# Attention steps of an eight-batch layer: inverse spreading on ScalarE, turned probabilities copied in halves, key slots one at a time, dummy transposes ahead of the expert tiles

### What does this kernel compute?

```python
# x [8, 128, 128], float32; H = 16 heads of 8, low-rank scores of rank 32, E = 8 experts, hidden 256, top 2
h = einsum('bsd,bdh->bsh', x, cond_W[cat]) + cond_b[cat][:, None, :]
q, k, v = heads(h @ Wq.T + bq), heads(h @ Wk.T + bk), heads(h @ Wv.T + bv)
q_lr, k_lr = einsum('bhtd,hdr->bhtr', q, Wq_lsr), einsum('bhtd,hdr->bhtr', k, Wk_lsr)
attn = softmax(where(causal_mask, -inf, q_lr @ k_lr.T / sqrt(32)))      # per batch and head, 128 x 128
x = x + merge(attn @ v) @ Wo.T + bo
du = zX * lap_along_channels(x) + zY * lap_along_tokens(x) + zR * x * (1 - x)
top_vals, top_idx = top_k(du @ Wg, 2); weights = softmax(top_vals)
out = x + sum over the 2 chosen experts of weight * ((silu(du @ W1[e]) * (du @ W2[e])) @ W3[e])
```

### Which lines change?

ScalarE makes all eight spreads of inverses, between its first and second four exponentials of a step; GpSimd and VectorE make none. Turned probabilities are copied in two halves of 512 columns with a semaphore each, and TensorE turns the first four blocks of the next step once the first half is copied. VectorE copies the first half always and the second half unless the step is 6, 8, 10, 12 or 15, where ScalarE does. ScalarE's two slots of the late keys are written ahead of steps 3 and 4 rather than together ahead of step 2; the late value projection moves from step 4 to step 6. VectorE's half of the diffusion that needs no Laplacian is a function of its own, and at the end it comes before `norm_y`. TensorE gets 25 transposes of the identity into an unused stretch of a score bank between the end of attention and the second tile, and the output projection of the last pair is put ahead of the turn of pair 2.

```diff
+        def second_half_by_act(n):
+            return n == STEPS - 1 or (n % 2 == 0 and 6 <= n < STEPS - 2)
...
 @block.gpsimd
-            spread_inverses(0)
             split_w12(2)
             add_output_bias(1)
-            spread_inverses(1)
             split_w12(3)
-            spread_inverses(2)
             channel_terms(0)
             repeat_du(0)
-            spread_inverses(3)
             carry_gates(0)
-            spread_inverses(4)
             channel_terms(1)
             send_tokens(0)
-            spread_inverses(5)
             repeat_du(1)
-            spread_inverses(6)
             carry_gates(1)
             send_tokens(1)
...
 @block.scalar
+            def spread_inverses(b):
+                act.wait_ge(inv_done, b + 1)
+                if b >= 2:
+                    act.wait_ge(invT_mm, b // 2)
+                nc.scalar.activation(inv_rep[:, b % 2, :].rearrange("i (h d) -> i h d", d=DH),
+                                     inv_sum[:, b, :].rearrange("i (h a) -> i h a", a=1).to_broadcast([T, H, DH]), ACT.Copy)\
+                    .then_inc(inv_spread, 1)
+
+            def copy_probsT_half(n):
+
+                act.wait_ge(pT_done, 2 * n + 2)
+                act.wait_ge(av_done, n - 1)
+                nc.scalar.activation(probsT[:, n % 2, QC:2 * QC, :],
+                                     ps_t[:, 512:1024].rearrange("j (c i) -> j c i", c=QC), ACT.Copy).then_inc(pT_cp[1], 1)
...
-                if n == 2:
-                    slots(1)
-                if n == 4:
-                    copy_v(1)
+                if n in (3, 4):
+                    late_slot(n - 1)
                 if n == 5:
                     copy_invT(0)
+                if n == 6:
+                    copy_v(1)
...
-                exps(n, 0, 2 * QC)
+                exps(n, 0, QC)
+                if n % 4 == 3:
+                    spread_inverses((n - 3) // 2)
+                if n % 4 == 0 and n >= 4:
+                    spread_inverses((n - 4) // 2 + 1)
+                if n >= 2 and second_half_by_act(n - 2):
+                    copy_probsT_half(n - 2)
+                exps(n, QC, 2 * QC)
+            spread_inverses(B - 1)
+            copy_probsT_half(STEPS - 1)
...
 @block.vector
+                if m >= 2:
+                    copy_probsT_half(m - 2, 0)
+                    if not second_half_by_act(m - 2):
+                        copy_probsT_half(m - 2, 1)
+                if m == STEPS - 1:
+                    tabulate_experts(0)
                 if m == STEPS:
-                    tabulate_experts(0)
-                if 2 <= m:
-                    copy_probsT(m - 2)
-                if m == STEPS:
+                    invert_sums(B - 1)
                     tabulate_rows(0)
-                    invert_sums(B - 1)
-                    spread_inverses(B - 1)
...
+            diffuse_along(2)
+            norm_y(3)
             diffuse(2)
-            norm_y(3)
...
 @block.tensor
-                for i in range(2 * QC):
-                    last = nc.tensor.transpose(ps_t[:, T * i:T * i + T], probs[:, n % 3, i, :], ident[:, :])
-                last.then_inc(pT_done, 1)
+                for i in range(2):
+                    if n:
+                        pe.wait_ge(pT_cp[i], n)
+                    for c in range(QC * i, QC * i + QC):
+                        last = nc.tensor.transpose(ps_t[:, T * c:T * c + T], probs[:, n % 3, c, :], ident[:, :])
+                    last.then_inc(pT_done, 1)
...
+            late_bank = ps_s[1][:, 768:1024]
...
             transpose_inverses(3)
+            keep_busy(3, late_bank)
             weigh_values(STEPS - 1)
+            keep_busy(4, late_bank)
+            project_out(3)
             transpose_du(2)
-            project_out(3)
+            experts[0] = load_expert(0)
+            keep_busy(8, late_bank)
             score_experts(2)
-            experts[0] = load_expert(0)
+            keep_busy(6, late_bank)
             turn_x(0)
+            keep_busy(4, late_bank)
             laplace_tokens(3)
             expert_up(0, experts[0])
```

More of the change, by code:

```diff
@@ L265, in adaln_attention_reaction_moe @@
         pT_done = sem("pT_done")
-        pT_cp = sem("pT_cp")
+        pT_cp = [sem("pT_cp0"), sem("pT_cp1")]
         av_done = sem("av_done")
@@ L521, in split_w12 @@
                                    ALU.subtract).then_inc(lo_done, 1)
[L523 to L529, removed]
             def channel_terms(p):
@@ L637, in copy_q, with slots, late_slot @@
                                      bias=bq_slot[:, 0:1]).then_inc(q_cp, 1)
[L639 to L647, removed]
+            def slots():
+                act.wait_ge(k_mm, 2)
+                for i in range(QC):
+                    last = nc.scalar.activation(k_slot[:, 2:HALF, i, :], ps_t[:, 0:256].rearrange("h (b t) -> h b t", t=T),
                                                 ACT.Identity, bias=bk_slot[:, i:i + 1], scale=slot_rows[:, i:i + 1])
                 last.then_inc(k_high, 1)
+            def late_slot(i):
+                act.wait_ge(k_low, 2)
+                nc.scalar.activation(k_slot[:, HALF:B, i, :], ps_u[:, :].rearrange("h (b t) -> h b t", t=T),
+                                     ACT.Identity, bias=bk_slot[:, i:i + 1], scale=slot_rows[:, i:i + 1])\
+                    .then_inc(k_high, 1)
+            def spread_inverses(b):
[10 more added lines that the diff above has]
+                                     ps_t[:, 512:1024].rearrange("j (c i) -> j c i", c=QC), ACT.Copy).then_inc(pT_cp[1], 1)
             def copy_v(half):
@@ L665, in exps @@
                     if i == 0 and n >= 3:
-                        act.wait_ge(pT_done, n - 2)
+                        act.wait_ge(pT_done, 2 * (n - 2))
                     h = QC * (i % QC) + 2 * z + i // QC
@@ L740, in _ @@
             copy_q(0)
-            slots(0)
+            slots()
             copy_v(0)
@@ L786, in row_max, with copy_probsT_half @@
                     .then_inc(max_done, 1)
-            def copy_probsT(n):
-                dve.wait_ge(pT_done, n + 1)
+            def copy_probsT_half(n, i):
+                dve.wait_ge(pT_done, 2 * n + 1 + i)
                 if n >= 2:
                     dve.wait_ge(av_done, n - 1)
-                nc.vector.tensor_copy(probsT[:, n % 2, :, :], ps_t[:, :].rearrange("j (c i) -> j c i", c=2 * QC))\
-                    .then_inc(pT_cp, 1)
+                nc.vector.tensor_copy(probsT[:, n % 2, QC * i:QC * i + QC, :],
+                                      ps_t[:, 512 * i:512 * i + 512].rearrange("j (c i) -> j c i", c=QC)).then_inc(pT_cp[i], 1)
             def slots(half):
@@ L814, in invert_sums @@
                 nc.vector.reciprocal(inv_sum[:, b, :], row_sum[:, b, :]).then_inc(inv_done, 1)
[L816 to L821, removed]
             def norm_y(p):
@@ L835, in first_residual, with diffuse_along @@
                                         xbo_all[:, 2 * p:2 * p + 2, :], ALU.add).then_inc(x1_done, 1)
-            def diffuse(p):
+            def diffuse_along(p):
                 dve.wait_ge(side_done, p + 1)
@@ L844, in diffuse @@
                 last.then_inc(dup_done, 1)
+            def diffuse(p):
                 dve.wait_ge(lap_done, p + 1)
@@ L1031, in _ @@
                 if m % 4 == 0 and 8 <= m < STEPS:
+                    diffuse_along((m - 8) // 4)
                     diffuse((m - 8) // 4)
+                if m >= 2:
[4 more added lines that the diff above has]
+                    tabulate_experts(0)
                 if m == STEPS:
-                    tabulate_experts(0)
-                if 2 <= m:
-                    copy_probsT(m - 2)
-                if m == STEPS:
+                    invert_sums(B - 1)
                     tabulate_rows(0)
-                    invert_sums(B - 1)
-                    spread_inverses(B - 1)
                 if m % 4 == 2:
                     invert_sums((m - 2) // 2)
+            diffuse_along(2)
+            norm_y(3)
             diffuse(2)
-            norm_y(3)
             first_residual(3)
@@ L1051, in _ @@
             find_places(2)
+            diffuse_along(3)
             diffuse(3)
@@ L1103, in project_v @@
                 if half:
-                    pe.wait_ge(k_low, 2)
-                    pe.wait_ge(k_high, 2)
+                    pe.wait_ge(pair_cp, invT_copied(0))
                 for b in range(HALF):
@@ L1115, in scores @@
                     pe.wait_ge(k_low, n // (2 * HALF) + 1)
-                if n in (HALF, 2 * HALF):
-                    pe.wait_ge(k_high, n // HALF)
+                if n == HALF:
+                    pe.wait_ge(k_high, 1)
+                if n == 2 * HALF:
+                    pe.wait_ge(k_high, 3)
                 if n == 1:
@@ L1139, in transpose_probs @@
                     pe.wait_ge(k_high, 1)
-                else:
-                    pe.wait_ge(pT_cp, n)
-                for i in range(2 * QC):
```

(28 more changed lines are left out.)

### What does the profiler show before the change?

The page is one execution under the profiler, slowest core; times in us unless marked ns, Lnnn a source line. Parts: engine busy times, 40 slices in busy tenths (PEclk is TensorE's granted clock), DMA queues, the critical chain, the costliest instruction groups (busy, mean ns, idle before and its releaser), DMA issues.

```text
span 158.2 us, 3739 instructions
## 1 busy us (share of the span) xinstructions
PE 129.7 (82%) x1055; PEld 88.4 (56%) x1055; DVE 104.4 (66%) x264; ACT 92.1 (58%) x379; POOL 94.4 (60%) x149
## 2 busy tenths in 40 slices
PE   5689997769999999599866799979999999998100
PEld 5576444425655655365544568857676786766100
DVE  5946689464969996779994757695565645675003
ACT  0415898978869796588501243757675676855100
POOL 7998999998051028701775264477777765557400
PEclk9999999999999999999999557999999999999655
DMA  3749999970000000100112244112343351113142
GB/s 90 201 110 331 224 368 424 410 323 9 2 4 2 0 4 17 51 0 4 36 34 60 65 81 104 35 55 81 105 115 107 100 182 35 54 36 99 50 133 66
DMA packets 15301, 16.64 MB, mean 105 GB/s; under 512 B 2226, under 2 KB 13746, under 8 KB 15026
## 3 DMA queue, kind: packets, MB, share of 16 engines
q1 hardware_dynamic: 11538, 12.43, 24.8%
q0 software_dynamic: 1792, 3.15, 7.0%
q10 hardware_dynamic: 1952, 0.82, 1.8%
HBM read 7.65 MB, written 8.75 MB: 104 GB/s over the span
## 4 chain that ended last, share of the span: by engine, by line
PE 40%; POOL 27%; issue 11%; DVE 8%; DMA 7%; ACT 3%; POOLq 0%; SPq 0%; ACTq 0%; DVEq 0%
PE ps_t L1269 10%; PE ps_s L1248 5%; POOL w_lo L520 4%; POOL sorted_du L570 4%; PE ps_s L1250 4%; PE ps_s L1249 4%; PE ps_s L1131 3%; PE ps_t L1143 3%; POOL fill L478 3%; DVE duT_lo L929 3%; DMA fill<-sorted_du 2%; DMA w_nat<-y_lines 2%; POOL w_hi L518 2%; PE ps_m L1157 2%; ACT duT_hi L706 2%
## 5 line engine op out<-in xcount | busy, mean ns | idle before, releaser
L669 ACT ACTIVATE probs<-ps_s,neg_max 128x128 f32<-128x128 f32 x128 | 44.9, 383 | 6.2 <-DVE neg_max L784 6.1
L578 POOL DMA_INDIRECT y_lines<-w_nat,fill x30 | 29.0, 967 | 14.4 <-ACT w_nat L728 10.7
L669 ACT ACTIVATION_READ_ACCUMULATOR probs<-ps_s,neg_max 128x1 f32 x128 | 28.6, 223 | 0.0
L784 DVE TENSOR_REDUCE neg_max<-ps_s 128x4 f32<-128x512 f32 x32 | 20.7, 683 | 9.5 <-PE ps_s L1131 9.4
L1269 PE MATMUL ps_t<-w_sb,hiddenT 128*128 x120 | 21.1, 299 | 1.6 <-ACT hiddenT L720 1.2
L792 DVE COPY probsT<-ps_t 128x1024 f32<-128x1024 f32 x16 | 19.5, 1218 | 4.0 <-PE ps_t L1143 4.0
L934 DVE SCALAR_TENSOR_TENSOR cond_w_sb<-cond_w_sb,ps_s 128x256 f32<-128x256 f32 x30 | 12.6, 419 | 14.5 <-ACT cond_w_sb L713 14.4
L1269 PEld LDWEIGHTS ps_t<-w_sb,hiddenT 128*128 128x128 f32 x120 | 16.5, 195 | 10.0 <-issue 9.5
L570 POOL DMA_INDIRECT sorted_du<-pay,place_i x16 | 15.7, 982 | 8.8 <-issue 7.2
L713 ACT ACTIVATE cond_w_sb<-ps_s 128x256 f32<-128x256 f32 x30 | 11.5, 383 | 13.5 <-PE ps_s L1250 13.0
L1143 PE MATMUL ps_t<-ident,probs 128*128 128x128 f32 x128 | 17.0, 276 | 1.7 <-DVE probsT L792 1.6
(11 more groups left out here) (221 smaller groups left out, 241.5 us busy)
## 6 DMA issues: line engine op xcount, KB each, us to landing
sorted_du<-fill SPq DMA_DIRECT2D x2, 2535.0 KB, 13.7
w_nat<-in_L_ffn_W_dram SPq DMA_DIRECT2D x2, 1024.0 KB, 8.5
fill<-sorted_du SPq DMA_DIRECT2D x30, 65.0 KB, 2.0
w_nat<-y_lines SPq DMA_DIRECT2D x3, 256.0 KB, 3.2
x_nat<-in_x_dram SPq DMA_DIRECT2D x2, 256.0 KB, 3.7
y_lines<-w_nat,fill POOLq DMA_INDIRECT x30, 2.3
cond_w_sb<-in_L_cond_W_dram SPq DMA_DIRECT2D x6, 64.0 KB, 2.7
out_dram<-x_nat SPq DMA_DIRECT2D x3, 128.0 KB, 2.1
```

What stands on the lines that cost most here:

```text
L578: pool.indirect_dma_start(out=y_lines[s], out_offset=bass.IndirectOffsetOnAxis(ap=x_tile(t)[:, D:D + 1].bitcast(I32), axis=0), in_=y_tile[ ...
L669: last = nc.scalar.activation(probs[:, n % 3, i, :], ps_s[z][:, T * i:T * i + T], ACT.Exp, bias=neg_max[:, z, i:i + 1], accum_out=row_sum[ ...
L784: nc.vector.tensor_reduce(neg_max[:, n % 2, QC * i:QC * i + QC], s_bank(n, i).rearrange("i (c j) -> i c j", c=QC), AX, ALU.max, negate=True)\
```

### How fast was the old version?

| quantity | value |
|---|---|
| median of 3 runs (lowest to highest) | 159.56 us (159.08 to 159.67) |
| the profiled execution: time, span | 159.94 us, 158.2 us |
| busy over the span: PE, DVE, ACT, POOL | 129.7, 104.4, 92.1, 94.4 us |
| 20 to 36 us: PE, DVE, ACT, POOL busy | 12.10, 11.13, 13.86, 15.70 us of 16.00 |
| 36 to 52 us: PE, DVE, ACT, POOL busy | 15.87, 12.37, 13.68, 6.27 us of 16.00 |
| 52 to 68 us: PE, DVE, ACT, POOL busy | 14.02, 12.59, 11.33, 7.57 us of 16.00 |
| 68 to 82 us: PE, DVE, ACT, POOL busy | 12.20, 13.30, 8.70, 6.62 us of 14.00 |
| copy of turned probabilities, 128x1024, DVE | 16 times, mean 1218 ns |
| spread of inverses, POOL | 7 times, mean 292 ns |

### What was predicted before the run?

The prediction took TensorE as the limit in mid-attention and the later tiles, with GpSimd's spreads stalling TensorE and ScalarE at both sides of mid-attention: 159.6 - 3.7 + 0.5 - 2.6 = 153.8 us, range 150.5 to 157.0 us.

### Did it help?

The kernel now needs 3.8% less time.

The change makes the kernel faster: 153.93 us against 159.62 us for the kernel before beside it (medians of four runs), a ratio of 0.9624 with a 95% interval of 0.9533 to 0.9715. The profiled execution of after took 152.48 us with a span of 150.7 us, the quickest of its runs (152.48 to 155.32); that of before took 159.94 us with a span of 158.2 us. The medians here are of all runs, while every ratio compares means of fast runs alone, without those more than 1.5% above the fastest of their kernel (here 165.97 us of before and 155.32 us of after). Each distance is that of one execution, with the falls of the clock that this execution happened to have.

A forecast was written before the change was run, and what follows sets the result against it.

The forecast's parts named there:

- step on the two waits: Attention, both sides of its middle: TensorE's waits of 1.75 and 1.66 us for GpSimd's spreads go, about 3 us.
- step on the sends: Pair 1's sends behind GpSimd's last spread: sorted tokens and first tile come 3 us earlier, counted once with attention's 3 us.
- term for halves and a relieved VectorE: Up to the first tile: copies in halves and VectorE's relief gain some 0.7 us more, making 3.7 us.
- term for what ScalarE pays: Attention: eight spreads and five copies cost ScalarE 6.0 us, of which 0.5 us in the first stage lengthens the path.
- clock term: Where the tiles begin: dummies restore full clock, 8.81 us of TensorE work becomes about 4.6, counted as 2.6 us gained.
- step that the tiles pass the gain on: The 47 us of tiles behind: TensorE-bound, 44.89 us busy; gains ahead reach the end, none are won in them.
- other side: Attention: ScalarE's 6.0 us hold back next scores, clock falls anyway, only 3.7 us gained: 161.9 us; slower by over 0.5%, 0.07.

### Why the total came out as forecast, and two of its terms did not

The forecast was 153.8 us, in a range of 150.5 to 157.0, and the kernel took 153.93 us. That it fell so near is in part luck. The forecast put 3.2 us on attention and the way to the first tile (3.7 gained, 0.5 paid); the two profiled executions show 5.3 us. It put 2.6 us on the clock where the tiles begin; they show 1.6 us there, and what the dummies bring is less. One term was 2.1 us too small, the other at least 1 us too large. These executions lie 7.5 us apart, the medians 5.7 us, as the profiled execution of the changed kernel was its quickest.

**The main cause is that the inverses are no longer spread on GpSimd, whose queue held them back behind other work.** The kernel before with that part of the change alone took 155.93 us against 160.25 us, a ratio of 0.9762 (0.9699 to 0.9825), where the whole change has 0.9624. The whole change with only that part undone lost all of its gain: 161.31 to 168.54 us in four runs, beside 158.65 to 164.65 us in 17 runs of the kernel before. In the kernel before, VectorE had the inverses of the second batch ready at 31.69 us,

```profile
31.45 0.24 DVE L814 RECIPROCAL inv_sum<-row_sum 128x16 f32<-128x16 f32 x1
```

and GpSimd spread them at 35.44 us. With the rest of the change in and the spreads back on GpSimd, it was 35.46 us, and TensorE waited 5.06 us for it.

**The step on the two waits was right in mechanism and near in size.** It said that TensorE's waits of 1.75 us and 1.66 us for GpSimd's spreads go, some 3 us. With the spreads alone moved, neither turn of inverses waited, and the way from the first scores to the last got 3.14 us shorter (57.44 to 54.30 us). In the whole change the first of the two waits is not gone but 0.89 us long, now for ScalarE.

**The step on the sends was right in mechanism.** It said that the first send of pair 1 comes some 3 us earlier, and that this and the shorter attention count once and not twice. The send came 8.4 us earlier in the whole change. Before the change the first tile did wait for these tokens at the end:

```profile
85.83 0.33 PE L1226 MATMUL ps_s<-ident,fill 128*128 128x128 f32 x1 [0.65 <-DMA fill<-sorted_du]
```

After it nothing stands there for a DMA, but the last step's scores are still 14.34 us ahead of the first tile, where they were 14.28: other work of the tail sets that stretch, the dummies among it. The earlier send was not run apart from the spreads, so what it is worth by itself is not shown.

**The term for halves and a relieved VectorE, 0.7 us, was too small, and one gain was not seen.** With both halves left to VectorE, the steps from 7 to 15 took 30.07 us instead of 28.79: ScalarE's half copies alone bring 1.3 us. The key slots of the second half, which were written together ahead of step 2's exponentials with a wait of 0.72 us for VectorE in front, were not priced at all. One at a time they bring the scores of step 4 forward by 2.0 us, shown by putting them back (13.86 us to step 4, as before; 11.84 in the whole change). Most of that is handed back by step 7, as ScalarE writes them later. How much stays could not be settled: some 0.85 us by a run in which the clock also fell.

**The term for what ScalarE pays, 0.5 us, was not found where the spreads moved alone.** With them alone the way to step 5, which has the first spread in it, was 17.78 us, unchanged, and the way to step 6 was shorter. In the whole change ScalarE also has the late slots in this stage, and TensorE waits the said 0.89 us for the second spread; how much of this the spreads themselves cost was not separated. A spread took 0.31 us where it stood by itself, instead of the 0.37 us that the forecast took; a half copy took 0.61 us. The Trainium skill, "ScalarE: Activation LUTs", section "What ACT_TABLE_LOAD costs", gives an ACTIVATE with immediate scale and bias 186 ns and 0.833 ns per column, which makes an estimate of 0.61 us for 512 columns; the trace agrees.

**The clock term, 2.6 us, failed.** The clock did what was said: 1.00 where the tiles begin, where it had been 0.52. But the products of TensorE were only a part of that stage. From the first product of the first tile to that of the sixth the profiled execution took 11.92 us instead of 13.53, 1.61 us less. With the dummies taken out of the changed kernel, this way took 1.06 us longer, the way to the first tile was 0.59 us shorter, and the kernel took 153.12 us, not slower than with them. With the dummies alone in the kernel before, the ratio was 1.0035 (0.9965 to 1.0106), which leaves no room for 2.6 us. Part of what a full clock wins is turned into waits. These are the weight loads for the places of the last pair, first before the change, then after it:

```profile
97.82 0.10 PEld L1198 LDWEIGHTS ps_m<-base_b,ident_b 128*128 128x128 bf16 x1 [0.46 <-DVE chosen_b L870]
```

```profile
90.35 0.10 PEld L1218 LDWEIGHTS ps_m<-base_b,ident_b 128*128 128x128 bf16 x1 [1.69 <-DVE chosen_b L882]
```

TensorE arrives sooner, and its weight loads stand 1.69 us instead of 0.46 for VectorE's choice of experts. The mistake was to halve the 8.81 us of busy time and grant 2.6 of the 4.2 us, without following the chain of that stage.

**The step that the tiles pass the gain on was right.** From the first product of the sixth tile to the end the traces have 57.73 us before and 57.70 us after.

**The other side** was that ScalarE's extra work would hold back the scores. That work did fill ScalarE (16.00 of 16 us between 20 and 36 us), but the scores came 5.34 us sooner by step 15: ScalarE itself had stood still for the turned inverses, 1.61 us at 36.32 us and 1.87 us at 67.04 us in the trace before, and these had waited for the spreads that it now makes.

### What carries over to other kernels?

A small operation on which a busy chain depends doesn't belong in a queue that holds long independent work, even if it is a little quicker there (0.29 us on GpSimd, 0.31 on ScalarE): what it costs is the queue ahead of it, and every other improvement of the chain turns into wait at that point until it is moved. Try it by moving that one operation alone, and by undoing it alone. Before a clock that has fallen is bought back with dummy work, follow the chain of that stage and count only the TensorE pieces in it that nothing else would replace; here 10 us at half clock were worth 1.1 us to the dummies, and they took 0.6 us of that themselves.

### What did the runs show of the hardware?

**A wait for another engine may cost twice.** In the kernel before with dummies alone, the 1.67 us wait at 66.58 us was followed by a clock at 0.50 between 70 and 74 us, 1.2 GHz instead of 2.4, and the score products took 2.08 us instead of 1.13; the profiled execution of before had the same wait (1.66 us) and kept the clock at 1.00. Where the wait was 5.06 us, the clock was 0.50 from 36 to 44 us. The Trainium skill, "TensorE: Matmul & The Clock Gate", section "Part 1: The HAM clock gate", says that "the default state is throttled, and activity releases the throttle"; these traces agree: in the kernel before with dummies alone TensorE was busy 4.00 of 4 us at 0.50 (70 to 74 us) and 4.00 of 4 us at 0.55 (74 to 78 us), and from 78 to 82 us the clock was 1.00. As the same wait kept the clock in one execution and not in another, it is not shown that the wait alone sets off the fall. Nor is it shown that fewer waits make falls rarer: with the spreads alone moved the four runs lay between 155.71 and 156.63 us, but the changed kernel with its late slots together had none of these waits for spreads and took 154.33 to 158.53 us.

**A full clock is worth little where TensorE is not the limit.** In eight traces the way from the first product of the first tile to that of the sixth took 11.75 to 11.92 us where the clock stayed at 1.00, and 12.82 to 13.53 us where it fell; at most 1.8 us lie between them.

**Recorded durations on ScalarE drift in a long run of exponentials.** Their mean rose from 383 ns before the change to 428 ns after it with the same work, but starts in an unbroken row stay 0.34 us apart in both traces: in after, one that starts at 30.23 us and is recorded with 0.54 us is followed by the next at 30.57. In such a row the distances between starts tell the cost, not the durations.
